# Layer-norm rows moved from VectorE to ScalarE, and a bias addition on POOL moved to the next batch, in an attention and mixture-of-experts kernel

### What does this kernel compute?

```python
a = attn(x)                      # causal softmax attention, 16 heads, output a @ Wo.T + bo
x = _layernorm(x + a)            # (x - mean) / sqrt(var + eps), no gain, no offset
logits = x @ gate_w.T
probs = softmax(logits)
top2_p, top2_i = top_k(probs, 2)
w = top2_p / max(sum(top2_p), 1e-10)
moe = w[:, 0] * expert[top2_i[:, 0]](x) + w[:, 1] * expert[top2_i[:, 1]](x)   # gelu(x w1 + b1) w2 + b2
x = _layernorm(clip(x + moe, -100, 100))
```

### What does the change do?

The four layer-norm row operations of a batch go from VectorE, as (y - mean) * rstd, to ScalarE, as y * rstd + moff with moff = -mean * rstd. POOL makes moff in two small operations, before and after the power that gives rstd. The rows are made at (2, 6) and (2, 8) instead of (2, 3) and (2, 5), on ScalarE behind the exponential of that bank; the copy of the rows into the second buffer goes from (2, 7) to (3, 1). The addition of the bias to the residual rows on POOL goes from group 2 of body `b` to group 0 of body `b + 1`, behind the first three masks.

```diff
-        LN_AT = {(2, 3): (0, 1), (2, 5): (2, 3)}
+        LN_AT = {(2, 6): (0, 1), (2, 8): (2, 3)}
...
                 pool.tensor_scalar(vpe[:], mv[:, :, 1], EPS, None, ALU.add).then_inc(S["vpe_ready"], 1)
+                pool.tensor_scalar(moff[:], mv[:, :, 0], -1.0, None, ALU.mult).then_inc(S["moff_link"], 1)
                 pool.wait_ge(S["vpe_ready"], b + 1)
                 turn()
                 pool.tensor_tensor(rstd[:], vpe[:], mhalf[:], ALU.pow).then_inc(S["rstd_ready"], 1)
+                pool.wait_ge(S["rstd_ready"], b + 1)
+                turn()
+                pool.wait_ge(S["moff_link"], b + 1)
+                turn()
+                pool.tensor_tensor(moff[:], moff[:], rstd[:], ALU.mult).then_inc(S["moff_ready"], 1)
...
                             send_rows(b, c, p, odd)
+                            if c == 0 and p == 0 and live(b - 1):
+                                add_bias(b - 1)
+                    if c == 0 and not live(b) and live(b - 1):
+                        add_bias(b - 1)
                     if c == 2 and not live(b) and live(b - 1):
                         reciprocal_spread(b - 1)
-                    if c == 2 and live(b):
-
-                        pool.wait_ge(S["x_loaded"], 16 * (b + 1))
-                        turn()
-                        if not (isinstance(b, int) and b == 0):
-                            pool.wait_ge(drained["wob"], b)
-                            turn()
-                        else:
-                            pool.wait_ge(S["gate_loaded"], 16 * 3)
-                        pool.tensor_tensor(xbo[:], xb[:], bo_bc[:].unsqueeze(1).to_broadcast([P, NQ, D]),
-                                           ALU.add).then_inc(S["xbo_ready"], 1)
...
+            def add_bias(b):
+
+                pool.wait_ge(S["x_loaded"], 16 * (b + 1))
+                turn()
+                if not (isinstance(b, int) and b == 0):
+                    pool.wait_ge(drained["wob"], b)
+                    turn()
+                else:
+                    pool.wait_ge(S["gate_loaded"], 16 * 3)
+                pool.tensor_tensor(xbo[:], xb[:], bo_bc[:].unsqueeze(1).to_broadcast([P, NQ, D]),
+                                   ALU.add).then_inc(S["xbo_ready"], 1)
...
+            def layernorm_rows(b, rows, odd):
+
+                if not (isinstance(b, int) and b < 2):
+                    act.wait_ge(S["scattered"], (b - 1) * NQ * TOPK * 16)
+                    act.wait_ge(S["xr_copied"], 16 * (b - 1))
+                act.wait_ge(S["moff_ready"], b + 1)
+                for i in rows:
+                    act.activation(x1s[odd][0][:, i, 0:D], y[:, i, :], ACT.Identity, bias=moff[:, i:i + 1],
+                                   scale=rstd[:, i:i + 1]).then_inc(S["x1_ready"], 1)
...
-                        if (c, k) == (2, 7) and live(b - 1):
+                        if (c, k) in LN_AT and live(b - 1):
+                            layernorm_rows(b - 1, LN_AT[c, k], 1 - odd)
+                        if (c, k) == (3, 1) and live(b - 1):
                             act.wait_ge(S["x1_ready"], NQ * b)
                             act.activation(x1s[1 - odd][1][:, :, 0:D], x1s[1 - odd][0][:, :, 0:D], ACT.Copy
                                            ).then_inc(S["x1b_ready"], 1)
...
-            def layernorm_rows(b, rows, odd):
-
-                if not (isinstance(b, int) and b < 2):
-                    dve.wait_ge(S["scattered"], (b - 1) * NQ * TOPK * 16)
-                    dve.wait_ge(S["xr_copied"], 16 * (b - 1))
-                dve.wait_ge(S["rstd_ready"], b + 1)
-                for i in rows:
-                    dve.tensor_scalar(x1s[odd][0][:, i, 0:D], y[:, i, :], mv[:, i, 0:1], rstd[:, i:i + 1],
-                                      ALU.subtract, ALU.mult).then_inc(S["x1_ready"], 1)
...
-                        if (c, k) in LN_AT and live(b - 1):
-                            layernorm_rows(b - 1, LN_AT[c, k], 1 - odd)
```

More of the change, by code:

```diff
@@ L119, in post_ln_attention_moe @@
         mhalf = sb("mhalf", [P, NQ])
+        moff = sb("moff", [P, NQ])
         x1s = [[sb(f"x1_{parity}_{choice}", [P, NQ, ROW]) for choice in ("first", "second")]
@@ L183, in post_ln_attention_moe @@
             gate_loaded gate_means gate_centred w_turned w_turned_out wo_gated gate_folded lg_link
-            stats_ready aggr_ready vpe_ready rstd_ready x1_ready x1_ids x1b_ready xr_copied
+            stats_ready aggr_ready vpe_ready rstd_ready moff_link moff_ready x1_ready x1_ids x1b_ready xr_copied
             top_link hot_ready rank_link pos_ready scattered slot_ready
```

### Where does the old version spend its time?

The page is one execution under the profiler, slowest core; times in us unless marked ns, Lnnn a source line. Parts: engine busy times, 40 slices in busy tenths (PEclk is TensorE's granted clock), DMA queues, the critical chain, the costliest instruction groups (busy, mean ns, idle before and its releaser), DMA issues.

```text
span 586.4 us, 12708 instructions
## 1 busy us (share of the span) xinstructions
PE 461.6 (79%) x3701; PEld 294.9 (50%) x3734; DVE 376.0 (64%) x931; ACT 332.7 (57%) x779; POOL 279.1 (48%) x427
## 2 busy tenths in 40 slices
PE   4489999999999999999999897601876777675690
PEld 1244454554554554554554453301776667564690
DVE  4487568868868868868868976351444445354195
ACT  3066776776776776776776667301545455353570
POOL 2013133435535535545545546654555665565084
PEclk9599999999999999999999999955889899899696
DMA  7944952352442452452442311015322222310653
GB/s 139 261 153 159 303 156 73 110 157 86 131 147 88 128 163 72 132 160 70 142 135 74 98 38 35 28 49 127 97 75 78 72 76 71 80 54 20 179 162 90
DMA packets 82499, 65.42 MB, mean 112 GB/s; under 512 B 9206, under 2 KB 77949, under 8 KB 82448
## 3 DMA queue, kind: packets, MB, share of 16 engines
q1 hardware_dynamic: 75344, 55.39, 33.3%
q0 software_dynamic: 4512, 8.54, 4.6%
q10 hardware_dynamic: 2592, 0.87, 0.7%
HBM read 37.41 MB, written 25.85 MB: 108 GB/s over the span
## 4 chain that ended last, share of the span: by engine, by line
PE 60%; issue 12%; DVE 12%; ACT 5%; DMA 5%; POOL 2%; another core or an unknown queue 2%; SPq 1%; POOLq 0%; DVEq 0%; ACTq 0%
PE psum L844 12%; PE psum L826 8%; PE psum L803 8%; PE psum L994 7%; PE psum L1005 7%; DVE nmax L1071 4%; PE psum L811 4%; PE psum L984 2%; PE psum L869 2%; PE psum L906 2%; PE psum L862 2%; PE psum L898 1%; PE psum L876 1%; PE psum L1024 1%
## 5 line engine op out<-in xcount | busy, mean ns | idle before, releaser
L662 ACT ACTIVATE probs<-psum 128x512 f32<-128x512 f32 x320 | 187.2, 597 | 96.9 <-PE psum L826 87.6
L1071 DVE TENSOR_REDUCE nmax<-psum 128x2 f32<-128x1024 f32 (+3 forms) x224 | 197.2, 910 | 54.5 <-PE psum L811 53.8
L556 POOL TENSOR_SCALAR_AFFINE_SELECT probs<-probs 128x256 f32<-128x256 f32 (+1 forms) x192 | 89.2, 485 | 171.2 <-ACT probs L662 166.8
L803 PE MATMUL psum<-kst,qst 128*128 128x512 bf16 (+2 forms) x510 | 111.4, 303 | 12.0 <-DMA qst<-dq 8.2
L826 PE MATMUL psum<-qst,kst 128*128 128x384 bf16 (+3 forms) x481 | 105.6, 296 | 1.4 <-ACT probs L662 0.9
L623 POOL DMA_INDIRECT o_dram<-probs,xs x77 | 76.9, 998 | 61.8 <-DVE probs L1288 39.0
L844 PE MATMUL psum<-probs,vst 128*32 128x512 f32 (+3 forms) x1024 | 88.4, 441 | 5.4 <-DVE nmpart L1089 4.2
L811 PE MATMUL psum<-bmask,bident 128*128 128x256 bf16 (+1 forms) x320 | 81.3, 254 | 0.1
L826 PEld LDWEIGHTS psum<-qst,kst 128*128 128x128 bf16 x512 | 42.2, 97 | 69.1 <-issue 32.7
L1005 PE MATMUL psum<-w_cur,hT_sb 128*128 128x128 f32 x308 | 53.2, 298 | 21.1 <-issue 13.9
L1288 DVE TENSOR_TENSOR probs<-psum,w_cur 128x128 f32<-128x128 f32 x77 | 22.2, 289 | 72.5 <-PE psum L1005 57.4
(11 more groups left out here) (161 smaller groups left out, 572.7 us busy)
## 6 DMA issues: line engine op xcount, KB each, us to landing
kst<-dk SPq DMA_DIRECT2D x64, 128.0 KB, 2.8
qst<-dq SPq DMA_DIRECT2D x32, 256.0 KB, 3.0
xs<-xs_dram SPq DMA_DIRECT2D x77, 66.0 KB
probs<-o_dram SPq DMA_DIRECT2D x16, 256.0 KB, 3.5
dk<-k SPq DMA_DIRECT2D x8, 384.0 KB, 2.6
dq<-q SPq DMA_DIRECT2D x8, 384.0 KB, 2.5
xT_sb<-in_xT SPq DMA_DIRECT2D x8, 256.0 KB
dk<-k SPq DMA_DIRECT2D x8, 256.0 KB, 2.6
```

What stands on the lines that cost most here:

```text
L556: pool.affine_select(out=view, in_=view, compare_op=ALU.is_ge, fill=0.0, base=0, pattern=[[0, view.shape[1]], [1, P]], channel_multiplier= ...
L662: act.activation(probs[:, c % 2, p, kk * T:(kk + 1) * T], ps_t[:, k % 2, :], ACT.Exp, scale=SCALE).then_inc(S["exp_done"], 1)
L803: pe.matmul(bank[:, at:at + w], qst[:, c, e, P * i:P * i + P], kst[:, c, h, e, 0:w], start=(at == 0), stop=False, skip_group_check=True)
L1071: last = dve.tensor_reduce(o, i, AX.X, ALU.max, negate=True)
```

### How fast was the old version?

| what | value |
|---|---|
| median of 3 runs | 587.43 us (586.55 to 589.56) |
| the profiled execution | 588.12 us, span 586.4 us |
| granted clock of TensorE, mean | 0.931 |
| PE / DVE / ACT / POOL busy, share of the span | 79% / 64% / 57% / 48% |
| the same in the stretch 207 to 249 us, busy us of 42 | 39.35 / 33.45 / 29.46 / 22.29 |
| additions of the bias on POOL (line 571) | 8, 1274 ns each |
| normalised rows on DVE (line 1204) | 32, 333 ns each |
| copy of the rows on ACT (line 706) | 8, 622 ns each |

### What happened to the run time?

The edit hardly moved the run time (+0.38%).

The changed kernel takes 590.0 us (median) against 587.78 us of the kernel before, run beside it: ratio 1.0038, with a 95% interval of 1.0025 to 1.0052, so about 2.2 us more. The profiled execution after has a span of 588.5 us, against 586.4.

A forecast was written before the change was run, and what follows sets the result against it. TensorE, busy 39 to 40 of every 42 us in attention, was taken as the bound, so only its waits count. Sum: -0.5 x 6 + 0.6 x 6 + 0.4, about +0.5 to +1 us: 588.0 us, range 584.5 to 590.6.

The forecast's parts named there:

- the bias move: Attention, groups 2 to 3: moving POOL's bias addition gives back at most 0.5 us per batch of TensorE's idle time.
- the rows on ScalarE: Ahead of the copy of oT: two new ScalarE operations cost 0.55 to 0.7 us per batch, summed as 0.6 x 6.
- the tail: After the last batch: one more wait and multiplication on POOL, gating slot numbers and scatters, cost about 0.4 us.
- its rival: Attention: oT copy delay absorbed, whole contended microsecond back in each of seven batches, 581 to 583 us; chance of faster 0.24.
- this delay fills the gap that the bias move opens: Attention: the late oT copy shifts TensorE's work, fills its idle 0.52 us and leaves 0.05 to 0.2 us more per batch.
- VectorE gains nothing from losing the rows: Attention: removing four row operations, about 1.3 us per batch, from VectorE gives nothing in a stretch that TensorE paces.

### Why was the prediction right in the range and wrong in its sum?

The forecast was 588.0 us, between 584.5 and 590.6, with no visible change; the kernel took 590.0 us, 0.38% more than before. It landed inside, but that is partly luck: all three terms of its sum (the bias move, the rows on ScalarE, the tail) were sized wrong, and what made the kernel slower was in none of them.

**The main cause of the slowdown is ScalarE fetching the code of its loop again at the jump back, once per launch.** From one jump to the next ScalarE executed 264 instructions before and 280 after. The trace then shows ScalarE standing still for 2.08 and 2.16 us behind the jump, three packets of code in that time where there were none, and a head group of 13.94 us in place of 10.95. With ScalarE's loop written out and everything else as changed, the kernel took 0.9974 of the time before; with 16 empty instructions added to the old loop (280 in all) and nothing moved, 1.0055; with the old loop written out, 1.0004. The intervals of the changed kernel with its loop (1.0025 to 1.0052) and without it (0.995 to 0.9999) do not touch. The prediction priced the added ScalarE work only by its durations and never asked what its instructions do to the loop. The Trainium skill, "Runtime: NRT & Kernel Launch", section "Instruction fetch mechanics", says that a taken branch whose target is outside the fetched window forces a fetch before execution goes on. The traces agree that such a stall exists. The page gives this engine room for 512 instructions in two blocks; by that size alone a loop of 280 would fit, and the measurement decides that it did not. Where the borders of the blocks fall in this loop was not looked into.

**That moving the bias addition gives back at most 0.5 us per batch, and is cancelled, was wrong; the direction was right.** The mechanism was read correctly: the comparison on VectorE took 1.22 us beside POOL's addition and takes 0.22 to 0.25 us without it. The bound was wrong, because it took the wait of one body for that of all. TensorE's wait behind the comparison was 0.52 us in the body that the prediction read, but 0.82 and 0.59 us in the looped bodies 3 and 5 and 1.50 us in body 6; with the addition moved it was gone, but for 0.31 us in body 6. The head groups with these waits fell by 0.58 to 0.88 us in bodies 2 to 5 and by 1.18 us in body 6, each within 0.1 us of the wait that it lost, and the last head group of the attention fell by 0.68 us. Alone, this part made the kernel 0.92% faster (582.33 us against 587.6), 5 us where 3 were priced. It thus lands in the range of 581 to 583 us that the prediction gave to its rival, in which the contended microsecond comes back in each of seven batches; but in four of the five bodies that gained, 0.6 to 0.9 us came back and not a whole one. The Trainium skill, "SBUF — State Buffer", section "Who interferes with whom", says that a VectorE instruction with two SBUF inputs contends with a GpSimd instruction that reads SBUF, while a reduction does not. The traces agree: beside the same addition a comparison of two SBUF tensors took 1.22 us, and the two reductions at its new place took 0.19 us each. (In the last body the moved addition does meet a VectorE operation with two SBUF inputs, which took 1.13 us there against 0.20 us for its neighbour.)

**That the rows on ScalarE delay the copy of oT, by 0.55 to 0.7 us per batch, was right in sign and wrong in detail.** One row operation took 482 ns and not the 366 ns of the nearest row, the pair 0.86 us, and TensorE's wait for the copy rose from 0.28 to 0.68 us. The Trainium skill, "ScalarE: Activation LUTs", section "What ACT_TABLE_LOAD costs", gives an activation with immediate scale and bias 186 ns and 0.833 ns per element, and 93 ns more for scale or bias each, where it is an operand per partition; for 128 elements and both operands an estimate by that page is 479 ns. The trace agrees with it (482 ns). The price was taken from a row with one such operand, which also reads PSUM and not SBUF. The delay on the path was nevertheless smaller than the 0.6 us that the sum took per batch: the head group that holds them grew by 0.41 to 0.46 us in bodies 2 to 5 and by 0.80 us in body 6. The step that failed is that this delay fills the gap that the bias move opens, and so cancels it. It does not: the group behind takes 10.31 us with the rows on ScalarE or on VectorE. Net of both, and without the stall, a looped body was 0.1 to 0.5 us shorter after the change, not 0.05 to 0.2 us longer. Nor was it the place directly ahead of the copy alone: with the rows made one and two banks earlier, and the loop written out, the group still took 10.6 to 10.96 us, and what takes the time there was not found.

**That VectorE gains nothing from losing the rows held** up to small change: with the bias already moved, taking the rows off VectorE shortened only the group of body 6 further, 9.59 to 9.16 us (where it took the last 0.31 us of TensorE's wait for VectorE with it), and that of body 1, 10.57 to 10.31 us, against 0.4 us more in the group ahead of it.

**The tail was right and half the size.** The two POOL operations for the offset and the wait between them were estimated at 0.4 us and cost 0.95 us on the way to the positions of the last scatters (10.08 us, against 9.13 with the offset made on VectorE in one operation, and 9.15 before).

By medians, with the loop's stall taken out: bias move -0.92%, rows and offset on ScalarE and POOL +0.66% (from 0.9908 to 0.9974), code fetch +0.64% (from 0.9974 to 1.0038). The profile of the changed kernel also shows body 7 with 1.3 us more than the run without the jump, at a granted clock of 0.60 between 366 and 370 us, where that run has 1.00. The waits of TensorE just ahead of it, 1.23, 0.20 and 0.61 us, stand in both runs alike, so the 1.3 us are the clock's; this is one execution of each, and whether it belongs to the change was not tried.

### What carries over to other kernels?

Moving work to an engine with a hardware loop moves instructions as well: count what it executes between jumps before and after, and look in the trace for idle time put down to "issue" and packets on the instruction queue right behind the jump. Where a VectorE row is much longer than its siblings of the same shape, look which POOL operation runs beside it, and read the wait behind it in every pass and not in one (0.52 to 1.50 us here) before pricing its removal. Try moving that operation alone first, since a change made of two parts can hide a 0.9% gain behind a loss. Price a row operation with scale and bias from SBUF by such an operation and not by one with a bias alone.

### What did the runs show of the hardware?

- ScalarE's loop of 264 executed instructions went round without a stall, and those of 280 stood still 2.15 us once or 2.1 us twice, whether the 16 more did work or not. The loop of 264 had no packet on the instruction queue from 196 to 290 us; those of 280 had three between 202 and 210 us. Where between them the limit lies, and whether the loop's place in the program counts, was not tried.
- An activation over 128x128 from SBUF to SBUF with scale and bias per partition took 482 ns, against 366 ns with a bias per partition from PSUM.
- Beside POOL's pass over 128x512 (1.28 us) VectorE operations over 128x56 with two SBUF inputs took 1.22 and 1.13 us in place of 0.2 us; VectorE's reductions from SBUF (0.19 us) and from PSUM (1.27 us for two, 1.29 us elsewhere) took no longer.
